# A group-norm, channel-attention and depthwise-convolution kernel: VectorE's statistics of a later image moved around the softmax

### Which function is being tuned?

```python
# x: (16, 256, 32, 32) f32; _gn: group norm over 32 groups, no scale or shift
def _L0_conv_ref(embedx, W_qkv, b_qkv, W_proj, b_proj):
    p = einsum('oc,bchw->bohw', W_qkv, embedx) + b_qkv          # q = k = v = p, 8 heads of 32 channels
    att = softmax(einsum('bhdn,bhen->bhde', p, p) * hw ** -0.5) # per head 32 x 32, over channels
    out = einsum('bhde,bhen->bhdn', att, p)
    return einsum('oc,bchw->bohw', W_proj, out) + b_proj
x = x + _L0_conv_ref(_gn(x), ...)
x = x + _L1_conv_ref(_gn(x), ...)   # depthwise 7 x 7, weights = codebook[hash] * sign, plus bias
return x
```

### What was edited?

In VectorE's order of a step, two of the four bn_stats of image i + 2 stay ahead of the softmax and two go behind the scaled maximum, beside ScalarE's exponentials. The group sums go behind the division that completes att. The columns of the norm (image_norm of image i + 2) go behind the first half of z and behind att times w and its sum; in step 0 they move in the same way. No instruction is added or removed.

```diff
                 if further and not only(i, 0):
                     dve.wait_ge(x_loaded[far], loads_until(cycle, turn, 2) * 16)
-                    sums = image_sums(far, QUARTERS)
+                    image_sums(far, QUARTERS[:2])
                 dve.wait_ge(s_done, i + 1)
                 dve.wait_ge(bias_ready, i + 1)
                 soft.start(i)
...
                 if further and not only(i, 0):
-                    group_stats(i + 2, sums)
+                    sums = image_sums(far, QUARTERS[2:])
                 dve.wait_ge(exp_done, i * 2 + 2)
                 soft.link(V.reciprocal(srec, ssum))
                 for h in range(CH):
...
                 if only(i, 0):
                     dve.wait_ge(x_loaded[2], 16)
                     group_stats(2, image_sums(2, QUARTERS))
-                if further:
-                    image_norm(i + 2, far)
+                if further and not only(i, 0):
+                    group_stats(i + 2, sums)
                 if more:
                     half_gram(i + 1, 0)
...
                 V.tensor_reduce(aw, w_att, AX.X, ALU.add).then_inc(aw_ready, 1)
+                if further:
+                    image_norm(i + 2, far)
                 if more:
                     half_gram(i + 1, 1)
```

### What does the profiler show before the change?

How to read it: one execution, slowest core, us unless ns; L and a number is a source line. 1 busy time by engine, 2 the same in 40 slices (tenths; PEclk the granted TensorE clock), 3 DMA queues, 4 the chain that set the end, 5 groups by cost and what they waited for, 6 DMA issues and landing times.

```text
span 493.0 us, 10114 instructions
## 1 busy us (share of the span) xinstructions
PE 458.0 (93%) x3176; PEld 398.8 (81%) x3176; DVE 424.2 (86%) x1102; ACT 335.0 (68%) x824; POOL 171.1 (35%) x181
## 2 busy tenths in 40 slices
PE   1879999999999799999999989899999999999994
PEld 1667777877787587778777879899999999999994
DVE  4878888988898788889887675899999999999894
ACT  1356766676667468656876467778888888888850
POOL 3210144325432431444145158324333342516120
PEclk9999999999999899999999999999999999999999
DMA  7655385646664644565424010262717253434445
GB/s 242 190 92 90 102 180 114 127 125 150 118 139 99 161 85 120 136 139 117 122 50 86 17 23 13 46 164 72 207 52 209 77 157 112 122 117 117 119 142 135
DMA packets 115339, 57.74 MB, mean 117 GB/s; under 512 B 74546, under 2 KB 109054, under 8 KB 115294
## 3 DMA queue, kind: packets, MB, share of 16 engines
q1 hardware_dynamic: 115308, 57.37, 47.2%
HBM read 24.69 MB, written 17.05 MB: 85 GB/s over the span
## 4 chain that ended last, share of the span: by engine, by line
PE 45%; DVE 20%; ACT 14%; POOL 8%; issue 8%; DMA 2%; SPq 1%; POOLq 0%; DVEq 0%; ACTq 0%
PE bank L1078 12%; PE bank L1080 11%; PE bank L1079 10%; POOL band L453 6%; ACT band L534 5%; ACT yT L528 4%; PE bank L980 3%; DVE band L735 3%; DVE bn L691 3%; DVE bias L799 2%; PE bank L925 2%; PE bank L1022 2%; POOL columns_room L430 2%; PE bank L1030 2%; PE bank L936 1%
## 5 line engine op out<-in xcount | busy, mean ns | idle before, releaser
L552 ACT ACTIVATE band<-bank,edge 128x192 f32<-128x192 f32 x488 | 154.1, 531 | 31.6 <-PE bank L1080 26.2
L1078 PE MATMUL bank<-yT,band 128*128 (+1 forms) x512 | 104.1, 285 | 1.4 <-DVE nt_room L896 1.4
L504 POOL TENSOR_TENSOR yT<-yT,soft_room 128x2048 f32 (+3 forms) x20 | 66.7, 3343 | 105.5 <-DMA soft_room<-shift_rows 104.8
L1080 PE MATMUL bank<-yT,band 128*128 (+1 forms) x512 | 99.0, 275 | 0.0
L453 POOL TENSOR_TENSOR band<-band 128x1024 f32<-128x1024 f32 (+2 forms) x45 | 61.8, 1374 | 100.2 <-ACT band L575 51.3
L1079 PE MATMUL bank<-yT,band 128*128 (+1 forms) x512 | 95.6, 268 | 0.0
L980 PE MATMUL bank<-nt_room,yT 128*128 128x256 f32 x384 | 86.8, 379 | 0.0
L1078 PEld LDWEIGHTS bank<-yT,band 128*128 128x128 f32 x512 | 77.5, 191 | 3.2 <-issue 1.7
L980 PEld LDWEIGHTS bank<-nt_room,yT 128*128 128x128 f32 x384 | 72.0, 190 | 9.3
L1080 PEld LDWEIGHTS bank<-yT,band 128*128 128x128 f32 x512 | 77.7, 192 | 0.0
L1079 PEld LDWEIGHTS bank<-yT,band 128*128 128x128 f32 x512 | 77.7, 192 | 0.0
(11 more groups left out here) (113 smaller groups left out, 641.9 us busy)
## 6 DMA issues: line engine op xcount, KB each, us to landing
out<-yT SPq DMA_DIRECT2D x15, 1024.0 KB, 5.9
yT<-in_x SPq DMA_DIRECT2D x11, 1024.0 KB, 5.5
band<-in_x SPq DMA_DIRECT2D x4, 1024.0 KB, 5.4
weights<-table_rows SPq DMA_DIRECT2D x16, 256.0 KB, 3.4
soft_room<-shift_rows SPq DMA_DIRECT2D x16, 128.0 KB, 6.3
yT<-in_x SPq DMA_DIRECT2D x2, 512.0 KB, 4.2
out<-yT SPq DMA_DIRECT2D x2, 512.0 KB, 3.8
band<-band SPq DMA_TRANSPOSE x30, 4.6
```

Source lines behind the costliest of these rows:

```text
L504: return pool.tensor_tensor(own, own, shifts[:, u, chans, images].rearrange("p c b -> p b c").unsqueeze(3) .to_broadcast([P, images.stop - ...
L552: ins = nc.scalar.activation(dst, src, ACT.Copy, scale=keep)
L1078: T.matmul(dst[:, c, :, :], band[:, par, CB + ch, :], src, start=True, stop=False)
L1080: ins = T.matmul(dst[:, c, :, 0:HG - 1], band[:, par, ch, :], src[:, :, 1:HG], start=False, stop=True)
```

### How long did it take before?

| | before |
|---|---|
| median of 3 runs | 496.51 us |
| profiled execution, its own time | 494.79 us |
| its span in the trace | 493.0 us |
| TensorE matmul busy | 458.0 us (93%) |
| VectorE busy | 424.2 us (86%) |
| ScalarE busy | 335.0 us (68%) |
| GpSimd busy | 171.1 us (35%) |
| granted TensorE clock, mean | 0.994 |
| VectorE's softmax maximum scaled (L812) | 16 times, from 28.4 to 280.5 us |

### What was expected?

It took a loop through VectorE, GpSimd and ScalarE, not TensorE, to bound the attention steps. Steps 1 to 13 lose 13 x 0.91 = 11.8 us and step 0 2.9 us, together 14.7 us: 511.2 us, range 505 to 515.

### Faster or slower?

Change in run time: +4.3%.

| | before | after |
|---|---|---|
| median | 496.48 us (494.47 to 497.06, 4 runs) | 516.82 us (514.77 to 519.71, 4 runs) |
| ratio after / before | | 1.0428, 95% interval 1.0387 to 1.0469 |
| profiled execution / its span | | 519.71 / 517.9 us |
| granted TensorE clock, mean | | 0.976 |

The kernel is 20.3 us slower. The profiled execution is the slowest of the four. All that is lost is lost in the attention steps: the last scaled maximum of the softmax (L812) starts at 305.37 us and not at 280.47, 24.9 us later, which is the whole difference of the two spans (517.9 - 493.0). (New lines moved the numbers behind the change by two: TensorE's L1000 was L998, L1024 was L1022.)

A forecast was written before the change was run, and what follows sets the result against it.

The forecast's parts named there:

- the two bn_stats at nothing: VectorE's attention steps: two bn_stats behind the maximum bring att forward some 1.2 us but delay the group sums equally; cancels.
- the term for step 0: Step 0: the columns wait for L840 as well, so ScalarE starts at about 41.85 instead of 38.92; 2.9 us once.
- The division now stands ahead of the group sums: VectorE, steps 1 to 13: the division, before hidden in the power's shadow, now delays the group sums by 0.58 us.
- z and att times w are longer than the power that they hide: VectorE, steps 1 to 13: this work ahead of the columns takes 1.46 us, against 1.13 us for the power's shadow.
- The way to the other side: If ScalarE's feed had slack: 13 x 0.55 = 7.2 us saved against step 0's 2.9, 492.2 us; faster by over 0.2%: 0.07.

### Why was the prediction wrong?

The prediction was 511.2 us (505 to 515); 516.82 us were measured. The direction and the bound, a loop and not TensorE, were right; the step that failed is the one that put the two bn_stats at nothing, and the term for step 0 was half its size.

The main cause is that mu of the later image, the end of VectorE's statistics and columns, came later in every step, and a loop hangs on mu: ScalarE's normalisations and splits, VectorE's second split, the next step's softmax. From mu to VectorE's second split it was 4.74 us before and 4.75 after, so nothing in between took up the delay. A plain step went from 16.20 to 17.36 us. In the rows the 1.16 us come to 0.33 for two softmax instructions that now run beside GpSimd, 0.58 for the division ahead of the group sums, and 0.24 for the columns (1.37 us behind the group sums in place of 1.13). With the columns of the norm alone put back ahead of z, the kernel took 506.7 us in place of 516.8; with the columns alone moved and all else as before, 520.9 us.

The prediction had the following terms:

- The division now stands ahead of the group sums, where the wait for the power had hidden it: 13 x 0.58 = 7.5 us. Right in kind. The difference between the kernel with only the bn_stats split (500.7 us) and that with the group sums behind att as well (506.7 us) is 6.0 us, and 0.47 us in a plain step (16.66 to 17.13): the wait for the power grew by the full 0.58 (0.55 to 1.13), and some 0.1 came back, as the group sums no longer stand right behind the last bn_stats.
- z and att times w are longer than the power that they hide: 13 x (1.46 - 1.13) = 4.3 us. Right in kind, and the size in part by luck. The change with step 0 as before took 511.2 us, 4.5 more than 506.7 with the columns back in every step. But a plain step differs by only 0.24 us (17.13 to 17.37, 3.1 us in 13 steps), as the columns start just before the work ahead of them ends. Two steps of that trace cost 0.9 us more, where the first half of z waited 0.80 and 0.68 us for ScalarE's copy, and the forecast has nothing of this.
- The two bn_stats behind the maximum cancel: 0 us. This step failed. The split alone made 500.7 us of 496.7. The two bn_stats themselves cancel but for some 0.1 us a step, yet the softmax came earlier into GpSimd's fold (its adding up of an earlier image's squares, 4.3 us long), and there its last instruction, 128 x 2, took 0.435 us in place of 0.17 and the sum with the transpose 0.67 in place of 0.61. With the fold cut to one channel the same split took 494.6 us, no slower than the 495.7 us of the kernel before.
- In step 0 the columns come 2.9 us later, once: half the size. The delay was 2.85 us, but TensorE's wait for z grew to 3.47 us with it, the granted clock behind it fell to 1.2 GHz for most of 8 us, and from ScalarE's normalisation to the scaled maximum of step 2 it took 2.66 us more than in the kernel with step 0 as before. All of step 0 was worth 5.6 us (516.8 to 511.2).

The measured terms are 4.0, 6.0, 4.5 and 5.6 us. Their sum is the whole loss by construction, as each is the difference of one kernel to the next (496.7, 500.7, 506.7, 511.2, 516.8 us), so it confirms none of them, and each carries some 2 us of scatter. The last part of the step-0 term rests on a comparison of two traces; a run that kept TensorE busy in that wait had the clock at 2.4 GHz but delayed the work behind it by 2.3 us, and so does not price it. That the wait brought the low clock is not shown.

The way to the other side that the prediction named, a feed from ScalarE with slack, did not exist: already before the change ScalarE started its normalisation 0.04 us after mu, and VectorE waited 0.24 us for ScalarE's last split behind it; in the kernel after ScalarE idled 2.46 us for mu.

The Trainium skill, GPSIMD Engine Reference, section Specifications, says that GpSimd shares its SBUF interfaces with VectorE and contends with VectorE instructions that have two SBUF inputs or run in a two-port mode. The trace agrees for the instruction with two SBUF inputs: the sum of att with its transpose took 0.425 us without the fold and 0.61 to 0.67 beside it, while the reduction with one input took 0.42 in every kernel compared. Which mode the 128 x 2 instruction ran in, no run here shows.

### What carries over to other kernels?

A wait that an engine fills with work of its own is only gained if the work is shorter than the wait and nothing had hidden there already; count what the wait hid before, and follow the value whose producer is pushed back (here mu) round its loop. When an instruction is moved in time, ask also what the other engines do at its new place: here two instructions of the softmax slid under a GpSimd operation and lost 0.33 us a step. A wait that grows on TensorE may be paid twice, once in itself and once in the clock behind it: here 2.85 us of delay were followed by 2.66 us more, with the clock at 0.59.

### What did the runs show of the hardware?

- A VectorE instruction on 128 x 2 float32 elements took 0.435 us beside a GpSimd tensor_tensor and 0.17 us without; the reduction over 128 x 256 was untouched at 0.42 us.
- The price is no fixed one: by the times, the VectorE instruction could not end before the GpSimd instruction that ran when it started. With only the bn_stats split, GpSimd's second instruction ran to 100.10 us and the 128 x 2 one, from 99.69, to 100.12; the sum with the transpose ended 0.28 us behind GpSimd's first (99.20 and 98.92). In step 14 of the kernel before, GpSimd's first instruction ran from 262.33 to 264.70, and that sum, 0.425 us without the fold, from 263.30 to 264.98: 1.68 us, again ending 0.28 behind.
- TensorE ran mostly at 1.2 GHz from 32 to 40 us (mean granted clock 0.57 to 0.59) in the profiled execution of four of the eight kernels and not of the others, with the same instructions in front of it. In the profiled run after, the half-clock stretch from 32 to 40 us put ScalarE's first copy of z 2.8 us later behind the maximum of step 0 (13.08 us against 10.25 before).
